# Two heads side by side in the second layer's causal attention

## What was changed

Queries of both heads of a pair are projected together (head 0 on partitions 0 to 63, head 1 on 64 to 127), keys likewise; one cast makes the leading part of each and one subtraction the rest. The plain score products use 64 rows for each head, from leading parts alone. The turned scores add three products of 64 rows a head, and a fourth that adds the maximum from rows of its own; the four products of head 0 alternate with those of head 1. One exponential, one sum and one reduction serve both heads. The mask is applied by products of 64 rows, the scale goes into the exponential, and the maxima are turned by products with a 16-bit identity that spread each one over 64 rows. Waits count pairs of heads instead of heads.

```diff
@@ tiles
+        leads = [[qhi[0][:], kst[:, 0, :]], [qhi[1][:], kst[:, 2, :]]]
+        lessers = [[q2[0][:], kst[:, 1, :]], [q2[1][:], kst[:, 3, :]]]
+        max_rows2 = [wt[:, i * BANK:(i + 1) * BANK].bitcast(BF16) for i in range(2)]
+        even_share = wt[:, S:S + D].bitcast(BF16)      # 1 / D
+        rows_of = [slice(0, D), slice(D, P)]
@@ GpSimd
-                nc.gpsimd.tensor_tensor(q2s[j][0:D, cols], qkf[m][0:D, cols], qhis[j][0:D, cols], ALU.subtract).then_inc(q_lo_ready, 1)
+                nc.gpsimd.tensor_tensor(lessers[k % 2][w][:, cols], qkf[w][:, cols], leads[k % 2][w][:, cols],
+                                        ALU.subtract).then_inc(lo_ready, 1)
...
-                    last = nc.gpsimd.tensor_tensor(total[:, c0:BANK], total[:, c0:BANK], unit[:, c0:BANK], ALU.add)
+                    last = nc.gpsimd.tensor_tensor(total[:, :, c0:BANK], total[:, :, c0:BANK], unit[:, :, c0:BANK], ALU.add)
@@ ScalarE
-                nc.scalar.copy(kst[D:P, j, cols], qkf[m][D:P, cols])
-                nc.scalar.copy(kst2[0:D, j, cols], qkf[m][D:P, cols])
-                nc.scalar.copy(qhis[j][0:D, cols], qkf[m][0:D, cols])
-                nc.scalar.copy(qhis[j][D:P, cols], qkf[m][0:D, cols]).then_inc(qk_hi, 1)
+                nc.scalar.copy(leads[k % 2][w][:, cols], qkf[w][:, cols]).then_inc(qk_hi, 1)
...
-                for m in range(2):
-                    for t in range(HALF):
-                        c0 = half * BANK + t * P
-                        last = nc.scalar.mul(q2s[k % 2 * 2 + m][MROWS, c0:c0 + P], turned[32 * t:32 * t + 32, :], 0.5)
-                last.then_inc(mt1_ready, 1)
+                nc.scalar.copy(max_rows2[k % 2][:, half * BANK:(half + 1) * BANK], ps[:, 7, :]).then_inc(mt1_ready, 1)
...
-                nc.scalar.activation(ring[s % RING][:, m, c0:BANK], ps[:, 2 + m, c0:BANK], ACT.Exp).then_inc(e_ready1, 1)
+                nc.scalar.activation(ring[s % RING][:, :, c0:BANK], ps[:, 2:4, c0:BANK], ACT.Exp, scale=SCALE).then_inc(e_ready1, 1)
@@ VectorE
-            def rest(k, m, half):
-
-                j, cols = k % 2 * 2 + m, slice(half * BANK, (half + 1) * BANK)
-                dve.wait_ge(qk_hi, 4 * k + 2 * m + half + 1)
-                nc.vector.tensor_tensor(kst[0:D, j, cols], qkf[m][D:P, cols], kst[D:P, j, cols], ALU.subtract).then_inc(qk_ready, 1)
...
-            def maxima1(k, m, t):
...
+            def maxima1(k, i):
+
+                t, part, d = split_of(i)
+                n = k * (SPLITS + 1)
+                dve.wait_ge(s1_psum, k * SPLITS + i + 1)
+                if k and i in (0, HALF):
+                    dve.wait_ge(mt1_psum, 2 * k - 1 + i // HALF)
+                tiles = ps[:, 6:8, 0:d] if k == 0 else ps[:, 0:2, 0:d]
+                nc.vector.tensor_reduce(neg1[t // HALF + part][:, t % HALF, :], tiles, AX, ALU.max, negate=True).then_inc(s1_max, 1)
+                if i == SPLITS - 1:
+                    dve.wait_ge(s1_max, n + SPLITS)
+                    nc.vector.tensor_tensor(neg1[1][:], neg1[1][:], neg1[2][:], ALU.min).then_inc(s1_max, 1)
@@ TensorE, plain scores
-                query = qhis[j][:, t * P:(t + 1) * P]
-                if t >= HALF:
-                    nc.tensor.matmul(ps[:, first, :], query, kst[:, j, 0:BANK], start=True, stop=True)
-                bank, c0 = (first + m, 0) if t < HALF else (first + 1, BANK)
-                d = (t + 1) * P - c0
-                nc.tensor.matmul(ps[:, bank, 0:d], query, kst[:, j, c0:c0 + d], start=True, stop=False)
-                nc.tensor.matmul(ps[:, bank, d - P:d], ident_h[:], mask_qk[:], start=False, stop=True).then_inc(s1_psum, 1)
+                query, key = leads[k % 2]
+                c0 = part * BANK
+                diagonal = t < HALF or part
+                for m in range(2):
+                    last = nc.tensor.matmul(ps[:, first + m, 0:d], query[rows_of[m], t * P:(t + 1) * P], key[rows_of[m], c0:c0 + d],
+                                            start=True, stop=not diagonal)
+                if diagonal:
+                    for r in range(2):
+                        for m in range(2):
+                            last = nc.tensor.matmul(ps[:, first + m, d - P + r * D:d - D + r * D], mask_block(mask_kq, swapped_kq, m, r),
+                                                    ident_h[rows_of[m], m * D:(m + 1) * D], start=False, stop=(r == 1))
+                last.then_inc(s1_psum, 1)
@@ TensorE, maxima turned
-                nc.tensor.transpose(turned, negm[half][:].rearrange("p a b -> p (a b)"), ident[:]).then_inc(mt1_psum, 1)
+                for t in range(HALF):
+                    for m in range(2):
+                        last = nc.tensor.matmul(ps[rows_of[m], 7, t * P:(t + 1) * P], neg1[half][:, t, m:m + 1].to_broadcast([P, D]),
+                                                ident_h[:], start=True, stop=True)
+                last.then_inc(mt1_psum, 1)
@@ TensorE, turned scores
                 if k or s:
-                    pe.wait_ge(e_ready1, 2 * (k * STEPS + s - 1) + m + 1)
+                    pe.wait_ge(e_ready1, k * STEPS + s)
...
-                nc.tensor.matmul(dst, kst[:, j, keys], qhis[j][:, queries], start=True, stop=False)
-                last = nc.tensor.matmul(dst, kst2[:, j, keys], q2s[j][:, queries], start=False, stop=not diagonal)
-                if diagonal:
-                    last = nc.tensor.matmul(ps[:, 2 + m, c0:c0 + P], ident_h[:], mask_kq[:], start=False, stop=True)
+                q1, k1 = leads[k % 2]
+                q2nd, k2nd = lessers[k % 2]
+                for x, y in ((k1, q1), (k1, q2nd), (k2nd, q1)):
+                    for m in range(2):
+                        nc.tensor.matmul(ps[:, 2 + m, c0:BANK], x[rows_of[m], keys], y[rows_of[m], queries], start=(x is k1 and y is q1),
+                                         stop=False)
+                for m in range(2):
+                    last = nc.tensor.matmul(ps[:, 2 + m, c0:BANK], even_share[rows_of[m], :], max_rows2[k % 2][rows_of[m], queries],
+                                            start=False, stop=not diagonal)
+                if diagonal:
+                    for r in range(2):
+                        for m in range(2):
+                            last = nc.tensor.matmul(ps[:, 2 + m, c0 + r * D:c0 + (r + 1) * D], mask_block(mask_qk, swapped_qk, m, r),
+                                                    ident_h[rows_of[m], m * D:(m + 1) * D], start=False, stop=(r == 1))
                 last.then_inc(st_psum1, 1)
```

More of the change, by code:

```diff
@@ L77, in gated_layers @@
         negm = [sb(f"negm_{i}", [P, HALF, 32]) for i in range(2)]
+        neg1 = [sb(f"neg1_{i}", [P, HALF, 2], BF16) for i in range(3)]
         chunk_rows = sb("chunk_rows", [P, 32])
@@ L356, in place_of, with sum_count, split_of @@
             return half, blk, max(0, blk - half * HALF) * P
-        def sum_count(k, s, m):
-            return k * 22 + 2 * (s if s < HALF else s - 1) + m + 1
+        def sum_count(k, s):
+            return k * (STEPS - 1) + (s + 1 if s < HALF else s)
+        def split_of(i):
+            return (i, 0, (i + 1) * P) if i < HALF else (HALF + (i - HALF) // 2, i % 2, BANK if i % 2 == 0 else ((i - HALF) // 2 + 1) * P)
         block = ctx.enter_context(nc.Block())
@@ L542, in halves_home @@
                                                            ALU.subtract), pool, step)
-                nc.gpsimd.tensor_copy(qkv_halves, aside).then_inc(halves_ready, 1)
+                for a in range(2):
+                    for w in range(3):
+                        last = nc.gpsimd.tensor_copy(
+                            qkv_halves[:, a, :].rearrange("p (i w m d) -> p i w m d", w=3, m=2, d=D)[:, :, w],
+                            aside[:, a, :].rearrange("p (i m w d) -> p i m w d", w=3, m=2, d=D)[:, :, :, w])
+                last.then_inc(halves_ready, 1)
                 pool.wait_ge(logits_psum, B)
@@ L567, in _ @@
-            for m in range(2):
-                lesser_queries(0, m, 0)
-                lesser_queries(0, m, 1)
+            nc.gpsimd.memset(even_share, 1.0 / D).then_inc(masks_swapped, 1)
+            pool.wait_ge(masks_swapped, 1)
+            swaps = [1]
+            for swapped, mask in ((swapped_qk, mask_qk), (swapped_kq, mask_kq)):
+                nc.gpsimd.tensor_copy(swapped[0:D, :], mask[D:P, :]).then_inc(masks_swapped, 1)
+                swaps[0] += 1
+                pool.wait_ge(masks_swapped, swaps[0])
+                nc.gpsimd.tensor_copy(swapped[D:P, :], mask[0:D, :]).then_inc(masks_swapped, 1)
+                swaps[0] += 1
+                pool.wait_ge(masks_swapped, swaps[0])
@@ L570, in _, with lesser_rows, sum_step1 @@
+            def lesser_rows(k, w, half):
+                cols = slice(half * BANK, (half + 1) * BANK)
+                pool.wait_ge(qk_hi, 4 * k + 2 * half + w + 1)
+                nc.gpsimd.tensor_tensor(lessers[k % 2][w][:, cols], qkf[w][:, cols], leads[k % 2][w][:, cols],
```

(176 more changed lines are left out.)

242 lines of the change are left out of this document (55 added, 187 removed).

## What the kernel has to compute

```python
qkv = jnp.einsum('bte,fe->btf', x, Wqkv).reshape(B, T, H, 3 * D)      # B=4, T=1024, H=8, D=64
q, k, v = jnp.split(qkv, 3, axis=-1)                                   # then (b, h, t, d)
q = q + pe[None, None]
k = k + pe[None, None]
scores = jnp.einsum('bhtd,bhsd->bhts', q, k) / jnp.sqrt(D)
scores = jnp.where(causal, scores, -jnp.inf)
probs = jax.nn.softmax(scores, axis=-1)
attn = jnp.einsum('bhts,bhsd->bhtd', probs, v)
out = jnp.einsum('btf,ef->bte', attn.transpose(0, 2, 1, 3).reshape(B, T, H * D), Wo)
```

## Where the time went without the edit

| | us |
|---|---|
| time, median of 3 runs | 2607.27 (2607.26 to 2608.49) |
| time of the profiled execution | 2607.08 |
| its span in the profile | 2605.1 |
| TensorE busy in the span | 2420.0 |
| VectorE busy | 2160.4 |
| ScalarE busy | 1833.6 |
| GpSimd busy | 1610.8 |
| TensorE, VectorE, ScalarE, GpSimd busy in the 140 us from 2020 to 2160 | 125.1, 93.6, 97.6, 82.6 |
| the same from 2160 to 2300 | 123.8, 94.7, 92.0, 86.2 |
| granted clock of TensorE in these two stretches | 0.96, 0.96 |

### Its profile

How to read it: one execution, slowest core, us unless ns; L and a number is a source line. 1 busy time by engine, 2 the same in 40 slices (tenths; PEclk the granted TensorE clock), 3 DMA queues, 4 the chain that set the end, 5 groups by cost and what they waited for, 6 DMA issues and landing times.

```text
span 2605.1 us, 46348 instructions
## 1 busy us (share of the span) xinstructions
PE 2420.0 (93%) x15944; PEld 1067.1 (41%) x15944; DVE 2160.4 (83%) x2536; ACT 1833.6 (70%) x3651; POOL 1610.8 (62%) x1493
## 2 busy tenths in 40 slices
PE   6899999999999999999999998999998898898887
PEld 3333333333333333333333335666674343343433
DVE  5499999999999999999999988878897667667764
ACT  5576667766677766677667756878888766766663
POOL 1278887878887788878788883300003566556555
PEclk9999999999999999999999998999999999999999
DMA  4000000000000000000000002000000000000000
GB/s 102 1 1 1 1 1 2 1 1 1 1 1 1 1 1 1 1 1 1 1 1 1 1 1 66 2 10 2 2 2 1 1 1 9 1 9 1 9 1 9
DMA packets 29355, 16.44 MB, mean 6 GB/s; under 512 B 8648, under 2 KB 28232, under 8 KB 29128
## 3 DMA queue, kind: packets, MB, share of 16 engines
q1 hardware_dynamic: 29128, 13.49, 2.0%
HBM read 11.39 MB, written 2.10 MB: 5 GB/s over the span
## 4 chain that ended last, share of the span: by engine, by line
PE 69%; DVE 16%; ACT 7%; issue 6%; POOL 1%; DMA 1%; SPq 0%; ACTq 0%; DVEq 0%; POOLq 0%
PE ps L1685 15%; PE ps L1646 8%; PE ps L1647 7%; PE ps L1623 5%; DVE negm L1122 4%; PE ps L2020 4%; DVE big L1136 4%; PE ps L1662 2%; PE ps L1884 2%; PE ps L1748 2%; PE ps L1609 2%; PE ps L1750 2%; PE ps L1749 2%; DVE negm L1363 2%; PE ps L1885 2%
## 5 line engine op out<-in xcount | busy, mean ns | idle before, releaser
L482 POOL TENSOR_TENSOR att_t<-att_t,big 128x512 f32<-128x512 f32 x640 | 824.2, 1288 | 80.6 <-ACT big L739 8.4
L739 ACT ACTIVATE big<-ps 128x512 f32<-128x512 f32 x1024 | 575.7, 595 | 321.4 <-PE ps L1647 316.4
L1122 DVE TENSOR_REDUCE negm<-ps 128x16 f32<-128x1024 f32 x512 | 616.9, 1205 | 71.2 <-PE ps L1624 70.7
L1136 DVE TENSOR_TENSOR big<-big,ps 128x1024 f32<-128x1024 f32 x512 | 608.5, 1210 | 3.5 <-PE ps L1672 3.1
L1685 PE MATMUL ps<-big 128*64 128x512 f32 x2048 | 526.0, 614 | 0.0
L1646 PE MATMUL ps<-qhi,kst 128*128 128x512 f16 x1024 | 393.6, 384 | 10.1 <-ACT big L739 9.2
L1647 PE MATMUL ps<-q,kst 128*128 128x512 f16 x1024 | 389.3, 380 | 0.0
L482 POOL TENSOR_TENSOR att_t<-big 128x512 f32<-128x512 f32 x128 | 161.9, 1265 | 185.6 <-PE ps L1662 132.8
L585 POOL TENSOR_TENSOR att_t<-att_t,vbd 128x512 f32<-128x512 f32 (+1 forms) x192 | 189.2, 1007 | 136.8 <-ACT vbd L981 136.8
L1363 DVE TENSOR_REDUCE negm<-ps 128x1 f32<-128x128 f32 (+7 forms) x256 | 189.4, 752 | 91.2 <-PE ps L1858 89.4
L1623 PE MATMUL ps<-kst,qhi 64*128 64x512 f16 x512 | 198.4, 388 | 26.9 <-DVE negm L1122 25.9
(11 more groups left out here) (259 smaller groups left out, 4635.6 us busy)
## 6 DMA issues: line engine op xcount, KB each, us to landing
x_sb<-in_L_attn_hidden_states SPq DMA_DIRECT2D x4, 512.0 KB, 5.2
big<-in_L_ffn_W SPq DMA_DIRECT2D x8, 256.0 KB, 3.0
big<-in_L_ffn_w SPq DMA_DIRECT2D x4, 512.0 KB, 6.2
big<-in_L_ffn_w SPq DMA_DIRECT2D x8, 256.0 KB, 6.3
out_x<-x_sb SPq DMA_DIRECT2D x4, 512.0 KB, 3.4
big<-in_L_attn_Wqkv SPq DMA_DIRECT2D x1, 768.0 KB, 7.7
big<-in_L_attn_w_q SPq DMA_DIRECT2D x1, 512.0 KB, 5.5
big<-in_L_attn_w_o SPq DMA_DIRECT2D x1, 512.0 KB, 6.4
```

The lines of the kernel that those rows point to most:

```text
L482: last = nc.gpsimd.tensor_tensor(w, e[:, 0] if u == 1 else w, e[:, u], ALU.add)
L739: nc.scalar.activation(weights_of(h)[:, u, :], ps[:, 2 + u % 2, :], ACT.Exp).then_inc(e_ready, 1)
L1122: nc.vector.tensor_reduce(negm[h % 2][:, t, 0:16], s_ps.rearrange("p (u c r) -> p c u r", u=U, c=NCH), mybir.AxisListType.XY, ALU.max, neg ...
L1136: nc.vector.tensor_tensor(e, e, ps[:, 5, :].unsqueeze(1).to_broadcast([P, 2, BANK]), ALU.mult).then_inc(p_ready, 1)
```

## Expected

ScalarE's casts were taken to bound each pair's chain, TensorE's work afterwards. From 39.8 to 34.5 us a pair, 15 x 5 = 75 us, 70 taken: 2537 us, range 2495 to 2590, faster 0.88.

## Measured

New time over old: 0.9565, so faster.

The changed kernel takes 2495.63 us (median of 4 runs, 2493.59 to 2495.93) where the kernel before takes 2607.88 us (2607.26 to 2611.38). The ratio is 0.9565 (95% interval 0.9549 to 0.9582): 112 us less.

What follows compares the result with a forecast made beforehand.

Steps and rivals of the forecast that it cites:

- Twelve casts fewer, 7.4 us of ScalarE on TensorE's path: Last stage, each head pair: twelve of sixteen ScalarE casts of 0.62 us, through which the chain passes, are removed, 7.4 us.
- TensorE's own work, about 30 us, then sets the pace: Last stage, each pair: with other products filling most gaps, TensorE's work of about 30 us bounds the turn.
- Some 4 to 5 us of waits are left, 34.5 us a pair: Last stage: TensorE and ScalarE take turns 12 times a pair; 4 to 5 us of waits remain, giving 34.5 us.
- Two halves side by side hold TensorE 0.32 us instead of 0.21 us, half of which sticks to forty pairs of products, 2 us: Turned scores: paired 64-row products held 0.32 us against 0.21 us for a full one; TensorE gives back about 2 us.
- 15 pairs at 5 us: Last stage: 5 us saved on each of 15 pairs, 75 us, of which 70 was taken.
- The first pair under the experts hardly moves: First head pair, under the experts: almost no gain expected, the reason for taking 70 of 75 us.
- The way to slower, 2645 us if the halves do not run together: Short product runs: without overlap, 36 more 512-column steps cost 7.7 us a pair, ending near 2645 us; slower given 0.08.

## Review

### Why the prediction was right about the direction and wrong about the size

The main cause of the 112 us: before the change, ScalarE cast the next pair's queries and keys sixteen times a pair, twelve of them in one row of 7.6 us ahead of an exponential that TensorE waited for (33.3 us of such waits in the loop); the change needs four casts. With twelve of the sixteen left out of the kernel before (in 14 of 16 pairs, attending with old keys) it took 2558.64 us against 2609.7 us, 51 us less, and these waits fell to 6.0 us. With twelve put back as bare load into the changed kernel it took 2566.15 us against 2495.63 us, 71 us more; there the next pair's plain scores waited for the last of the casts itself, 55.9 us in the loop. So the casts are worth 51 to 71 of the 112 us. The cost is one of order, not of busy time: ScalarE was busy only 26 of some 38 us of a turn.

Second comes TensorE's own work: the plain scores, halved by the change, cost 28.4 us when issued twice in the changed kernel. The traces also say where the 63 us lie that leaving out casts did not give. Between that kernel and the changed one, the loop starts 13.1 us earlier, TensorE is busy 34.1 us less in the loop, and it idles 13.8 us less there. Without the casts, TensorE of the kernel before still waited 14.3 us for maxima from VectorE, 8.7 us for positions added by VectorE and 4.1 us for the small copies of maxima on ScalarE; in the changed kernel 4.8 us of waits for maxima are left of these, beside 5.7 us for which the profile names no cause. What each of these smaller changes is worth by itself was not measured.

The forecast, point by point:

- *Twelve casts fewer, 7.4 us of ScalarE on TensorE's path.* Right in kind: a cast of 128 rows takes 0.62 us as one of 64 rows did, so twelve casts are gone. Of the 7.4 us, 4.0 reached TensorE: leaving the casts out shortened a plain turn of the loop from some 37.6 to 33.6 us.
- *TensorE's own work, about 30 us, then sets the pace.* Right: it is busy 29.0 us of a turn of 29.9 us, and 1.9 us of products a pair added to the changed kernel cost 1.8 us a pair.
- *Some 4 to 5 us of waits are left, 34.5 us a pair.* This is the step that failed. 0.9 us are left and a plain turn takes 29.9 us; over 15 turns, those with output projections included, TensorE idles 21.8 us, 1.5 us a turn, and a turn takes 32.6 us on average. TensorE and ScalarE do take turns over the two banks twelve times a pair, but the products with the values, the projections and the next pair's plain scores fill these gaps: with the exponential issued as two, 0.7 us more ScalarE work a pair, the kernel stayed at 2495.49 us.
- *Two halves side by side hold TensorE 0.32 us instead of 0.21 us, half of which sticks to forty pairs of products, 2 us.* Wrong in size. The extra 0.1 us stands where 64-row products follow or precede full-height ones, not between them: eight in a row leave after 0.88 us. The Trainium skill, "TensorEngine Tiling (Array Packing)", section "Tiling Modes", Key Properties, says that a change of the tiling mode drains TensorE. The trace agrees as far as a loss of 0.1 us at such changes goes: in the kernel before a full product starts at 801.01 us, a 64-row pair at 801.32 us and the next full-height one at 801.64 us; in the changed kernel a 64-row pair at 2092.01 us and the next full-height one at 2092.34 us.
- *The clock* was left out of the sum, and the length of the turns does not show it. Before, TensorE's granted clock was 0.95 to 0.96 over the plain turns up to 2272 us, with 0.43 us for 512 columns behind a pause of 2.45 us, and 1.00 over those from 2312 us on; both kinds took 37.4 to 37.9 us (but for one of 39.1 us), as TensorE waited 1.3 us or more longer for VectorE in the second kind. After the change it is 1.00 over every plain turn. Where nothing else fills in, the clock does count: with the casts put back into the changed kernel, the turns with a stretch at the slower clock took 35.2 to 36.4 us, those without 34.0 us.
- *15 pairs at 5 us.* Too little: over 15 turns the loop gained 97.8 us, 6.5 us a turn. A plain turn gained some 7.7 us, but not every turn did. The output projections, twice some 3.8 us at each change of sequence, used to fall in good part into the waits (two of the three turns with both took 39.8 us, a plain one 37.6 us) and now stand in full (37.5 against 29.9 us). The forecast had started from one of these turns of 39.8 us.
- *The first pair under the experts hardly moves.* Wrong: the loop's first sums over the keys come 13.5 us earlier. The experts' last addition starts 7.9 us sooner (1984.4 against 1976.5 us), and the twelve casts of the second pair, in a row from 1988.1 to 1995.7 us of the kernel before, are gone. With casts put back from the second pair on, 8.7 of the 13.5 us came back. Why the experts end sooner was not tested.
- *The way to slower, 2645 us if the halves do not run together.* It did not come about, but its price was about right: with a wait between head 0's and head 1's products the kernel took 2660.62 us.

So the forecast of 70 us fell short of 112 us because it kept waits in the loop that other products fill once the casts are gone (75 us forecast there, 97.8 us measured), and because it put the time ahead of the loop at next to nothing (13.5 us).

### What to carry to other kernels

A run of small casts in an in-order stream is dear when an instruction that another engine waits for stands behind it, however idle the engine is on average: count its length against the work that the waiting engine has left. When such a wait goes, ask of each remaining wait what would cause it. Do not add what a faster clock would give without a look at turns at either clock: here they took the same time, since another wait came up. Measure several turns of a loop before one is taken as typical; the one looked at first here was 1.5 us longer than the rest. Where a product needs only 64 of the 128 rows, putting two heads on the two halves makes a cast, a subtraction or a copy serve both at the price of one, and the products cost no more as long as both halves stay fed.

### What the runs showed of the hardware that was not expected

Products on different row halves need not alternate in the program. In the changed kernel each step of the turned scores has four products of head 0 on rows 0 to 63 and four of head 1 on rows 64 to 127, in turns. With head 0's four issued ahead of head 1's four the kernel took 2496.11 us (one run) against 2495.63 us in turns, and the trace shows the same starts in twos (2102.53, 2102.76, 2102.97, 2103.19 us). With a semaphore wait between the fours it took 2660.62 us (one run). So a half that is free takes its next product past at least three that wait for the other half, but not past a wait. The Trainium skill, "TensorE: Matmul & The Clock Gate", section "The mechanism" of its part on packing small matmuls, says that products start and end strictly in program order, and that weight loads are pulled ahead of running products. The trace here disagrees for the starts of products on different row halves, and the measurement decides.
